# A four-layer graph network on one core: 32 dense node groups moved from a phase of their own to the edge-gather stages, with four groups in flight over three PSUM places

## The diff under test

- The dense phase of its own shrinks from 13 to 5 iterations of four groups. Beside level 0 run 7 iterations of four dense groups with four edge groups each; beside levels 1, 3, 4 and 5 run 4 iterations of four dense groups with seven edge groups each. The fourth PSUM place holds the edge sum, as before, so the four dense groups take the other three places in turn: `turns` gives every PSUM use of the plan a place, and `wait_place` makes PE wait for the last reader of the use three back. The two beside plans are new.
- The in-degrees of destinations, and whether an edge is the first of its destination, come from forward and backward scans over the sorted ids in the set-up, no longer from gathered node information.
- POOL's requests are re-ordered: source rows, then node information of sources, then destination rows, the last 224 of these 588 inside the source phase. Node information of destinations is asked for beside level 0, where the destination rows were; `light_weights`, a small block behind level 0, uses it. The rows pass through a ring of four buffers instead of two. ACT stores the first 18 groups of them; SP stores the others.
- DVE makes the `join` of the dense phase, POOL that of level 0; the other beside stages keep it on DVE.
- The one-hot ring has 7 places instead of 14, and some set-up buffers are freed early. The beside stages' row buffers move out of `buf[3]`, which is now the fourth group's.

```diff
-BESIDE = (0, 1, 3, 4, 5)
-BESIDE_IT = 4
-BESIDE_SLOTS = 3
-BESIDE_EDGES = 7
+BESIDE = {0: (7, 4), 1: (4, 7), 3: (4, 7), 4: (4, 7), 5: (4, 7)}
+BESIDE_PLANS = {
+    4: "gask 226 weigh 422 gsum 367 gcopy 525 ends 556 turn_x 109 copy_x 138 centre1 127 square1 207 sum1 212 "
...
+    7: "gask 72 weigh 306 gsum 386 gcopy 464 ends 490 turn_x 62 copy_x 141 centre1 119 square1 156 sum1 173 "
...
-    def __init__(self, env, sem, tag, plan, n, source=False, dve_joins=False, slots=US, after=None):
+    def __init__(self, env, sem, tag, plan, n, source=False, dve_joins=False, slots=US, after=None, regions=None):
         self.after = after
+        self.places = self.turns(plan, regions) if regions else None
...
-    def ps(self, j):
+    LAST_READ = dict(turn_x="copy_x", centre1="norm1", turn1="affine1", centre2="norm2", turn2="affine2",
+                     centre3="norm3", turn3="copy3", hidden="relu", sage="add")
+
+    WRITTEN_BY = dict(copy_x="turn_x", square1="centre1", norm1="centre1", exp1="turn1", affine1="turn1",
+                      rows_y="turn_y", square2="centre2", norm2="centre2", exp2="turn2", affine2="turn2",
+                      square3="centre3", norm_x1="centre3", norm3="centre3", copy3="turn3", relu="hidden",
+                      rows_h="turn_h", add="sage")
+
+    def turns(self, plan, regions):
+
+
+        order = [(name, j, late) for _, name, j, late in plan.events if name in self.LAST_READ]
+        assert len(order) % regions == 0
+        return {(name, j): (i % regions, [order[(i - k) % len(order)] + ((i - k) // len(order),)
+                                          for k in range(regions, 2 * len(order) + 1, regions)], late)
+                for i, (name, j, late) in enumerate(order)}
...
+    def wait_place(self, pe, stage, it, j):
+
+        if self.places and stage in self.LAST_READ:
+            _, before, late = self.places[stage, j]
+            for name, slot, its_late, turn in before:
+                then = it + (late + turn - its_late)
+                if not isinstance(it, int) or 0 <= then < self.n:
+                    read = self.LAST_READ[name]
+                    if read in self.DVE.names:
+                        pe.wait_ge(self.dve_s[slot], self.DVE.at(then, read))
+                    else:
+                        pe.wait_ge(self.act_s[slot], self.ACT.at(then, read))
+                    break
+
+    def ps(self, j, stage):
+
+        j = self.places[stage, j][0] if self.places else j
         return self.psum[:, j, 0:GW]
...
+                dve.tensor_tensor(same[:, :, 1:P], ids_f[:, 1, :, 1:P], ids_f[:, 1, :, 0:P - 1], ALU.is_equal
+                                  ).then_inc(runs, 1)
+                dve.wait_ge(runs, 1)
+                for b in range(2):
+                    dve.tensor_tensor_scan(run[:, 0, b, :], same[:, b, 0:P], ones_sq[0:HB, :], 0.0, ALU.mult, ALU.add
+                                           ).then_inc(runs, 1)
+                    dve.tensor_tensor_scan(run[:, 1, b, ::-1], same[:, b, P:0:-1], ones_sq[0:HB, :], 0.0, ALU.mult,
+                                           ALU.add).then_inc(runs, 1)
+                dve.wait_ge(runs, 5)
+
+                dve.scalar_tensor_tensor(out=run[:, 1, :, :], in0=run[:, 0, :, :], scalar=-1.0, in1=run[:, 1, :, :],
+                                         op0=ALU.add, op1=ALU.add).then_inc(runs, 1)
+                dve.tensor_scalar(run[:, 0, :, :], run[:, 0, :, :], 1.0, None, ALU.is_equal).then_inc(runs, 1)
...
-        DENSE_IT = 13
+        DENSE_IT = 5
         SRC_IT = EP // ROWS
         assert SRC_IT * ROWS == EP
-        assert DENSE_IT * US + len(BESIDE) * BESIDE_IT * BESIDE_SLOTS == DENSE and 2 * NG == (DENSE_IT + 1) * US
+        assert (DENSE_IT + sum(n for n, _ in BESIDE.values())) * US == DENSE
...
-            HR = 14
...
+            HR, RING = 7, 4
...
-            dense_chain = Chain(locals(), sem, "d", D_PLAN, DENSE_IT)
+            dense_chain = Chain(locals(), sem, "d", D_PLAN, DENSE_IT, dve_joins=True)
...
+            EARLY = 18
+
+            def stores_after(lo, hi):
+
+                return [NG + u for u in range(NG) if lo <= int(5.4 + 0.875 * u) < hi]
+
+            def store_ring(engine, n):
+
+                engine.wait_ge(rows_in[n % RING], 16 * G * (n // RING + 1))
+                to = src_x if n < NG else dst_x
+                engine.dma_start(edge_rows(to, n % NG), wide(ring(n))).then_inc(rows_out[n % RING], 16)
...
+                    if stage == "norm1" and US * it + j < NG - EARLY:
+                        store_ring(sp, EARLY + US * it + j)
...
+                        for n in stores_after(US * it + j, US * it + j + 1):
+                            store_ring(sp, n)
...
+                ROWS_D, INFO = ET, 2 * ET
+
+                def ask(lo, hi):
+                    for q in range(lo, min(hi, 3 * ET)):
+                        t = q % ET
+                        if ROWS_D <= q < INFO:
+                            if q == ROWS_D:
+                                pool.wait_ge(node_out, 16)
+                            pool.indirect_dma_start(
+                                out=info_flat[:, t, :], out_offset=None, in_=node_dram,
+                                in_offset=bass.IndirectOffsetOnAxis(ap=idx_node[:, t:t + 1], axis=0),
+                            ).then_inc(info_in, 16)
+                        else:
+                            n, ids = (t // G, idx_src) if q < ROWS_D else (NG + t // G, idx_dst)
+                            if t % G == 0:
+                                wait(pool, rows_out[n % RING], 16 * (n // RING))
+                            pool.indirect_dma_start(
+                                out=ring(n)[:, (t % G) * P:(t % G + 1) * P], out_offset=None, in_=x,
+                                in_offset=bass.IndirectOffsetOnAxis(ap=ids[:, t:t + 1], axis=0),
+                            ).then_inc(rows_in[n % RING], 16)
+
+                FIRST = 3 * ET - 8 * NG
+                ask(0, FIRST)
 
                 def source(stage, it, j):
+                    if stage[:-1] == "ask":
+                        k = FIRST + 8 * (US * it + j)
+                        ask(*((k, k + 3), (k + 3, k + 6), (k + 6, k + 8))[int(stage[-1])])
                     source_chain.pool(pool, stage, it, j, ring_free)
 
-                dense_then_source(pool, dense, source, rolled=False)
-                pool.wait_ge(info_in, 16 * 2 * NG * G)
+                dense_then_source(pool, lambda stage, it, j: None, source, rolled=False)
+                pool.wait_ge(info_in, 16 * ET)
...
-                with act.Fori(0, NG // 2) as i:
-                    for p in range(2):
-                        act.wait_ge(rows_in[p], i * (16 * G) + 16 * G)
-                        act.dma_start(edge_rows(src_x, 2 * i + p), wide(extra[:, 4 + p, :])).then_inc(rows_out[p], 16)
+                for n in range(EARLY):
+                    store_ring(act, n)
 
...
-    N_IT, SLOTS, EDGES = BESIDE_IT, BESIDE_SLOTS, BESIDE_EDGES
-    assert EDGES == 7 and NG == N_IT * EDGES
...
+    N_IT, EDGES = BESIDE[level]
+    assert NG == N_IT * EDGES
+    edge_stages = dict.fromkeys(("gask", "weigh", "gsum", "gcopy", "ends"), EDGES)
+    PLAN = Plan(BESIDE_PLANS[EDGES], others=edge_stages)
+    ahead = [n for l, (n, _) in BESIDE.items() if l < level]
+    base = (env["DENSE_IT"] + sum(ahead)) * US
...
-        chain = Chain(env, sem, "b", PLAN, N_IT, dve_joins=True, slots=SLOTS)
+        chain = Chain(env, sem, "b", PLAN, N_IT, dve_joins=level > 0, regions=US - 1)
...
+                if stage == "gask" and level == 0:
+                    for k in range(G):
+                        t = ET + n * G + k
+                        pool.indirect_dma_start(
+                            out=info_flat[:, t, :], out_offset=None, in_=env["node_dram"],
+                            in_offset=bass.IndirectOffsetOnAxis(ap=idx_node[:, t:t + 1], axis=0),
+                        ).then_inc(info_in, 16)
+                elif stage == "gask":
+                    wait(pool, summed, n + (1 - IN_BACK[j]))
                     for k in range(G):
                         t = n * G + k
                         pool.indirect_dma_start(
-                            out=to[:, k * P:(k + 1) * P], out_offset=None, in_=source,
-                            in_offset=bass.IndirectOffsetOnAxis(ap=ids[:, t:t + 1], axis=0),
-                        ).then_inc(arrived[b], 16)
+                            out=rows[IN[j]][:, k * P:(k + 1) * P], out_offset=None, in_=table,
+                            in_offset=bass.IndirectOffsetOnAxis(ap=idx_lvl[:, t:t + 1], axis=0),
+                        ).then_inc(gathered[IN[j]], 16)
+                else:
+                    chain.pool(pool, stage, it, j, passed)
```

More of the change, by code:

```diff
@@ L206, in pe @@
     def pe(self, pe, stage, it, j):
-        B, ps, mm = self.B, self.ps, None
+        B, ps, mm = self.B, lambda j: self.ps(j, stage), None
+        self.wait_place(pe, stage, it, j)
         def turn(k):
```

(106 more changed lines are left out.)

133 lines of the change are left out of this document (75 added, 58 removed), and 12 rows, old and new, of tables (BESIDE_PLANS, PLAN).

## The program it belongs to

```python
edge_index = jnp.stack([src, dst])                    # 25,000 edges, sorted by dst
x = _layernorm(x + _L0(x, edge_index, edge_weight, ln_gamma, ln_beta))   # two GCN layers
x = _layernorm(x + _L1(x, edge_attr_128, edge_index.T, W_obj, b_obj, W_rel, b_rel))
x = _layernorm(x + _L2(x, edge_index, W1_self, W1_neigh, b1, W2_self, W2_neigh, b2))  # SAGE
x = _layernorm(x + _L3(x, edge_index))                # LightGCN
# _L0, twice:
norm = deg_row[row] ** -0.5 * deg_col[col] ** -0.5 * edge_weight
agg = segment_sum(norm[:, None] * x[row], col)        # sums over edges
h = x + agg
x = elu((h - mean(h)) * rsqrt(var(h) + 1e-5) * gamma + beta)
# _L2, twice (relu between): x @ W_self.T + mean_over_edges(x[src]) @ W_neigh.T + b
# _L1: relu(segment_sum(relu(x[src] @ W_obj.T + ... + x[dst] @ W_obj.T), dst))
# _L3: segment_sum(x[row] / sqrt(deg(row) * deg(col)), col), deg = out-degree
```

## Baseline

| what | value |
| --- | --- |
| time, median of 3 runs | 4504.05 us (4503.51 to 4505.21) |
| the profiled execution | 4501.55 us, its span 4499.8 us |
| PE / DVE / ACT / POOL busy | 3340.6 / 2770.2 / 2402.2 / 2416.9 us |
| share of the span | 74% / 62% / 53% / 54% |
| mean granted PE clock | 0.885 |
| HBM read and written | 467.64 and 312.10 MB, 173 GB/s |

### Its profile

The page is one execution under the profiler, slowest core; times in us unless marked ns, Lnnn a source line. Parts: engine busy times, 40 slices in busy tenths (PEclk is TensorE's granted clock), DMA queues, the critical chain, the costliest instruction groups (busy, mean ns, idle before and its releaser), DMA issues. The chain is left out here.

```text
span 4499.8 us, 68428 instructions
## 1 busy us (share of the span) xinstructions
PE 3340.6 (74%) x24672; PEld 2956.5 (66%) x24672; DVE 2770.2 (62%) x3531; ACT 2402.2 (53%) x3788; POOL 2416.9 (54%) x2148
## 2 busy tenths in 40 slices
PE   6917999997999577677758688667688777777552
PEld 5916788886777566567657577566656666666452
DVE  6916888886888466456648522676623665576431
ACT  0006999996999465466637422246535652366210
POOL 5767777772333277247722477037603770177476
PEclk8958999998999799789979888899888988899775
DMA  2341222224776488765569587775586648955542
GB/s 71 91 126 47 71 71 74 75 73 142 249 250 224 145 270 253 223 197 181 170 191 258 167 242 241 230 224 184 165 247 183 195 156 254 262 181 177 165 146 66
DMA packets 676482, 780.15 MB, mean 173 GB/s; under 512 B 73823, under 2 KB 529201, under 8 KB 676280
## 3 DMA queue, kind: packets, MB, share of 16 engines
q1 hardware_dynamic: 588024, 663.44, 46.7%
q0 software_dynamic: 62720, 101.20, 9.2%
q10 hardware_dynamic: 25536, 12.85, 1.0%
HBM read 467.64 MB, written 312.10 MB: 173 GB/s over the span
## 5 line engine op out<-in xcount | busy, mean ns | idle before, releaser
L1124 POOL DMA_INDIRECT buf<-level,idx_lvl x784 | 833.4, 1063 | 832.9 <-POOLq L155 580.4
L220 PE MATMUL psum<-center,buf 128*128 128x128 f32 x5880 | 747.7, 284 | 120.2 <-ACT buf L279 76.8
L220 PEld LDWEIGHTS psum<-center,buf 128*128 128x128 f32 x5880 | 717.4, 200 | 170.2 <-ACT buf L279 93.7
L348 DVE TENSOR_REDUCE small<-buf 128x7 f32<-128x896 f32 x560 | 595.2, 1079 | 356.5 <-ACT buf L284 331.6
L211 PE MATMUL psum<-ident,buf 128*128 128x128 f32 x4312 | 611.0, 288 | 224.1 <-DVE buf L342 95.0
L211 PEld LDWEIGHTS psum<-ident,buf 128*128 128x128 f32 x4312 | 508.6, 148 | 287.2 <-DVE buf L342 133.8
L312 ACT ACTIVATE buf<-psum,cols 128x896 f32<-128x896 f32 x560 | 593.9, 1097 | 119.6 <-PE psum L211 111.2
L342 DVE TENSOR_TENSOR buf<-psum,small 128x896 f32<-128x896 f32 x448 | 478.8, 1083 | 55.0 <-ACT small L304 53.3
L284 ACT ACTIVATE buf<-psum 128x896 f32<-128x896 f32 x420 | 383.6, 920 | 213.9 <-PE psum L220 204.1
L831 POOL DMA_INDIRECT info<-node,idx_node x392 | 404.1, 1031 | 124.4 <-issue 115.0
L369 DVE SCALAR_TENSOR_TENSOR buf<-buf 128x896 f32<-128x896 f32 x252 | 274.0, 1087 | 127.7 <-ACT buf L312 126.6
(11 more groups left out here) (179 smaller groups left out, 6298.2 us busy)
## 6 DMA issues: line engine op xcount, KB each, us to landing
level<-buf SPq DMA_DIRECT2D x280, 448.0 KB, 3.3
extra<-sums SPq DMA_DIRECT2D x168, 448.0 KB, 4.3
buf<-level SPq DMA_DIRECT2D x168, 448.0 KB
sums<-extra SPq DMA_DIRECT2D x140, 448.0 KB, 6.1
buf<-in_x_dram SPq DMA_DIRECT2D x112, 448.0 KB, 3.3
out_dram<-buf SPq DMA_DIRECT2D x112, 448.0 KB, 2.6
buf<-match SPq DMA_DIRECT2D x108, 448.0 KB, 5.4
extra<-match SPq DMA_DIRECT2D x60, 448.0 KB, 5.6
```

The source lines that it names most:

```text
L220: mm = pe.matmul(ps(j)[:, at], B(j, k)[:, at], m, start=not bias, stop=not bias or last_of_bank(t))
L348: step(dve.tensor_reduce(small[:, j, 4 if last else 0, :], wide(B(j, 5 if last and not source else 2)), AX_X, ALU.add))
L1124: pool.indirect_dma_start(out=to[:, k * P:(k + 1) * P], out_offset=None, in_=source, in_offset=bass.IndirectOffsetOnAxis(ap=ids[:, t:t + 1 ...
```

## Measured

Change in run time: -2.9%.

The changed kernel takes 4371.52 us, median of 4 runs (4365.46 to 4377.65), against 4503.78 us: ratio 0.9706, 95% interval 0.9690 to 0.9723. That is 132 us faster, where 229 were forecast; the time lies 3 us inside the upper end of the forecast range (4180 to 4375 us). The profiled execution took 4377.65 us with a span of 4375.8 us; TensorE is busy for 3299.8 us (75%), DVE 2811.5, ACT 2416.0, POOL 2403.9, at a mean granted clock of 0.903.

The account below looks back on a forecast made before the run. TensorE was taken to bound the dense phase and beside stages, POOL the source phase. From 4504 us: -65 start, -410 dense groups, +5 joins, +45 POOL, +136 level 0, +60 other levels, giving 4275; range 4180 to 4375, 8 in 10.

Parts of the forecast that it names:

- 410 us for 32 groups: Dense phase, TensorE 94% busy: 32 fewer groups at 12.8 us each take off 410 us.
- 65 for an earlier start: Dense phase start: ten of ScalarE's eleven stores moved to SyncE let its first copy start earlier, -65 us.
- 45 for POOL in the source phase: Source phase: 224 requests put into it make POOL the limit instead of TensorE, +45 us.
- 5 for joins on VectorE: Dense phase: the joins made on VectorE add about 5 us.
- The prediction's own prices for a request: Source phase: 224 POOL requests at 1.25 to 1.4 us each with issue, in order with elu1 and join.
- the old start as one stop: Dense phase start: ScalarE waits at 320.99 us behind storing all 28 gathered row groups; removing that gives -65 us.
- the price of the edge stages: Five beside stages, lengthened by the added dense groups: +136 us at level 0, +60 for the four others.
- 28 groups of 14 us at 93% plus 35 us to fill and drain: Level 0: 12.1 us a group plus 1.9 of edge sum; 456 us against some 320 before, +136.
- 265 + 35: Levels 1, 3, 4 and 5: 16 groups take 265 us plus 35 to fill and drain, 300 each, +15 each.
- 285 us for the old length: Levels 1, 3, 4 and 5: length of each before the change, against 300 after.
- just under: Levels 1, 3, 4 and 5: POOL's request stream of 250 to 280 us stays just under the 300 us stage.
- The rival: Beside stages: three PSUM places carry no more than three slots, 25 us a dense group; about 4920 us, slower 0.04.

## Looking back

### Why the prediction was right in direction and too large

**The main cause of the gain: TensorE's idle time in the edge stages took in dense groups at less than their price in the dense phase.** A dense group cost 12.9 us in its own phase before, where TensorE was 94% busy (13.3 in the five iterations that are left, with joins on VectorE), but it lengthened an edge stage by 11.2 us at level 0 and by 8.3 us elsewhere, since TensorE was busy there only 210 to 223 of 300 us. By these prices the 32 groups account for 101 of the 124 us between the two spans: 413 in the dense phase (32 x 12.9), less the 312 that came back. The idle time was in good part a wait for gathered rows: VectorE's weigh steps, which the edge sums need, waited for them at level 1 54.7 us before (2000 to 2310 us) and 12.5 us after (1750 to 2060 us). TensorE's edge sums waited 44.0 us for the weigh steps before, and no longer do.

```profile
...
DVE buf L1156 <- DMA buf<-level,idx_lvl: 54.7, 16, 7.4
...
PE psum L1141 <- DVE buf L1156: 44.0, 16, 7.1
...
```

With 16 groups put back from levels 1, 3, 4 and 5 into the dense phase, the first part took 168.5 us more, these four stages 136.2 less, and the kernel 4414.42 us instead of 4371.52; level 1's wait for rows was 44.2 us again. For level 0 the price is read from the traces alone: no run puts its 16 groups back, and the gather and store of the destination rows left that stage at the same time. Beside them its weigh steps had waited 71.1 us for rows that are loaded directly, and now wait 3.2. So what the groups cost there by themselves is not shown. The granted clock rose with the added work, too: over the whole stage from 0.87 to 0.94 at level 0 and from 0.87 to 0.91 at level 1; how much of the low price comes from it was not taken apart.

**The first part was forecast well.** The forecast took off 410 us for 32 groups and 65 for an earlier start, and added 45 for POOL in the source phase and 5 for joins on VectorE: 425 off. 435.4 were measured. That the sum fits so well is partly luck, as two misses in it offset each other: the start gained more than forecast, and POOL cost more. ScalarE's first dense copy did come 67 us earlier, but when ScalarE was made to store all 28 row groups again, a first copy 58 us later cost only 25 us at the end. The reason is POOL: it works off 364 requests before the source phase's first addition, which came at 576.03 us, and TensorE stood 34.4 us for it. In the steady source phase TensorE issued 166 instead of 178 instructions in 25 us beside a POOL 86% busy (279 of 325 us): 15.7 instead of 14.6 us a group, some 29 us for 28 groups, which with the 34.4 makes about 63 for the 45 forecast. (The prediction's own prices for a request, 419 to 453 us of POOL against 410 of TensorE, had given 9 to 43.) The prediction had also read the old start as one stop; a second one stood in that trace, 20 us in which TensorE waited for a POOL addition behind node-information requests, so that 87 us and not 65 could be won there:

```profile
...
372.98 3.36 PE L220 MATMUL psum<-center,buf 128*128 128x128 f32 x14 [19.99 <-POOL buf L391]
...
```

**The step that failed is the price of the edge stages: +196 us forecast, +312 measured.** The prediction priced level 0 at 28 groups of 14 us at 93% plus 35 us to fill and drain, and each other stage at 265 + 35.
- Fill and drain were sized too small, in all five stages. Level 0 took 7 iterations of 63.1 us, 442, and 53 beside them; the others 4 of 68.9 to 69.7, 275 to 279, and 50 to 51. Some 16 us too little, five times, is about 79 us. The old level 1 already took 39 us beside four iterations of 64.4. With a fourth group in flight, the plan puts more dense steps behind the last edge sum: from the last weigh step to the end of the stage (the first copy of `carry_sums`) level 1 took 47.8 us, 20.5 before the change (2285.2 to 2305.7), and 28.1 with one group less in flight. The new plan also shortened the head, from the first request to the first weigh step, from 27.7 to 13.3 us, so head and tail together grew from 48 to 61. Moving the edges did not help: with all edge steps of these four stages a fifth of an iteration later that tail fell to 38.4 us, the first weigh step came 14.8 us later, and the kernel took 4398.35 us.

```profile
...
L1156 DVE TENSOR_TENSOR buf<-buf,w_gcn x28: 1079/1091/1093, 2036.6 to 2285.2; 128x896 f32<-128x896 f32 x28
...
```

- The pace was missed by 4 to 5%: 63.1 us an iteration at level 0 for 60.2, 68.9 to 69.7 for 66.2 elsewhere, some 71 us in all. TensorE was taken to be busy 93% of the time and was so 87% (303 of 350 us) and 86% (172 of 200) in the steady part of levels 0 and 1. Part of level 0's is a wait for PSUM: with three norms reading SBUF, so that a place came free earlier, its iteration fell to 60.7 us and the stage by 17.9. In the four other stages the same kernel held back POOL's requests as well and took 3 to 9 us longer, so it prices no places there. The Trainium skill's page "Trainium Kernel Development and Optimization", section "Best Practices", says that consistent bubbles can mean that SBUF or PSUM ran out. The trace agrees in part: TensorE waits 1.1 us for a norm once in every group at level 0, but a kernel with all four places taken in turn, the edge sum among the users, was no faster (4377.90 us).
- Taking 285 us for the old length of the four later stages, which was 291 to 297, gave back 38 us of that error; 320 instead of 316 at level 0 added 4. Together that is the 116 us between 196 and 312.

**POOL's request stream in levels 1, 3, 4 and 5 was rightly called "just under" the stages' length, but it is not free.** It runs 274.8 us at level 1 after the change, back to back. Without any request in these four stages the kernel took 4343.33 us, 34 us less in those stages by the traces: 2 to 3% of each. What sets the rest of their pace is then the dense chain in its plan, by exclusion only; at level 0 alone was part of it (the wait for places) taken out by itself.

**The rival did not come about.** The prediction's rival was that three PSUM places would carry no more than the three groups in flight before, one dense group in 25 us, and make the kernel slower; level 0 runs a group in 15.8 us.

### What to carry to other kernels

Work moved beside an underused stage costs less than in its own phase, but price it by the stage's fill and drain too: those are paid once per stage, they grew here with the number of chains in flight (a tail of 28.1 us with three, 47.8 with four), and five short stages pay them five times. Before counting an earlier start, look for the queue that will now be the last to be ready; here it was POOL's in-order list of requests. When an in-order plan has a tail, shifting one stream against the other may only turn the tail into a head.

### What the runs showed of the hardware

An indirect request of POOL takes 0.94 us in most cases (123 of 169 at level 1 of the changed kernel took at most 0.96), and up to 1.87 us when it meets certain VectorE steps. The timeline at level 1 of the changed kernel, POOL and VectorE:

```profile
...
1883.94 0.95 POOL L1247 DMA_INDIRECT ring<-level,idx_lvl  x1 [0.30 <-issue]
...
1888.86 1.08 DVE L419 SCALAR_TENSOR_TENSOR buf<-buf 128x896 f32<-128x896 f32 x1
...
1889.24 1.53 POOL L1247 DMA_INDIRECT ring<-level,idx_lvl  x1 [0.30 <-issue]
...
1892.23 1.09 DVE L423 TENSOR_TENSOR buf<-buf 128x896 f32<-128x896 f32 x1
1892.32 1.82 POOL L1247 DMA_INDIRECT ring<-level,idx_lvl  x1 [0.30 <-issue]
...
```

The two long requests start while VectorE runs an operation with two SBUF inputs and end 0.83 and 0.82 us after that operation's end. Between 1770 and 2010 us 36 of 169 requests took over 1.3 us, and all 36 started while VectorE ran an operation with two SBUF inputs: 36 of the 53 that started so, none of the other 116. The kernel whose norms read SBUF shows it on one and the same step: of 22 requests that started during a norm that reads PSUM one took over 1.3 us (VectorE's next operation, with two SBUF inputs, had begun by then), and of 35 that started during a step of that line (392) in the other run, all with SBUF inputs, 21 did, in the same window. The mean was 1.12 us with VectorE busy 169 of 200 us (1825 to 2025 us), and 1.06 us with it busy 138 (1985 to 2185 us) in the kernel with 16 groups put back: dense work on VectorE lengthens the gather stream beside it. The Trainium skill's page "SBUF — State Buffer", section "SBUF: two separate sides", says that VectorE and GpSimd share a port pair as an exclusive lock, taken for a whole instruction by, among others, a VectorE operation with two SBUF inputs, and by that one only against a GpSimd operation that reads SBUF. The trace agrees with such a lock, with the 1.53 and 1.82 us requests above beside 0.95; a request does name a list of row numbers in SBUF (`idx_lvl`), but which of its steps waits no run shows.
